# Two mixtures of experts on slots, with their results fetched by indirect DMA

### Which function is being tuned?

```python
# level 1 (T = 1024 tokens xt, E = 16 experts)
C = 2 * math.ceil(T / E)
m1 = m1 * (loc1 < C)                      # best expert of each token, if it has room
m2 = m2 * (loc2 < C)                      # second best
dispatch = d1 + d2                        # 0/1, (token, expert, slot)
combine = g1[:, None, None] * d1 + g2[:, None, None] * d2
xin = jnp.einsum('tec,td->ecd', dispatch, xt)
h = jnp.einsum('ecd,edf->ecf', xin, fc1_w) + fc1_b[:, None, :]
h = jax.nn.gelu(h, approximate=False)
eout = jnp.einsum('ecf,efd->ecd', h, fc2_w) + fc2_b[:, None, :]
...
# level 2 (8 experts), C = ceil(0.25 * T)
buf = buf.at[top1, s1].set(x, mode='drop')
buf = buf.at[top2, s2].set(x, mode='drop')
h = jax.nn.relu(jnp.einsum('ecd,edf->ecf', buf, w1) + b1[:, None, :])
y = (jnp.einsum('ecf,efd->ecd', h, w2) + b2[:, None, :]) * (1.0 - MOE_TOKEN_DROPOUT)
return g1[:, None] * y1 + g2[:, None] * y2   # y1, y2: a token's rows of y
```

### Which lines change?

One function, `gathered_experts`, takes the place of `dispatched_experts` and, in level 2, of `experts`. Each expert's tokens are gathered into slots by 0/1 products as before, now with 128 or 256 slots. The results of an expert's slots are stored in DRAM, and behind the last expert GpSimd starts, for each of the 8 tiles and each of a token's two choices, an indirect DMA that fetches the 128 rows of the tile's tokens; VectorE adds them to X with the gate of the choice. The row numbers and gates are worked out on VectorE from what the routing stage keeps. The loops over the experts are unrolled; level 1 has four weight buffers, level 2 two.

```diff
-    c["slot_number"] = np.broadcast_to(np.arange(P) + 1.0, (P, P))
+    c["slot_number"] = np.broadcast_to(np.arange(2 * P) + 1.0, (P, 2 * P))
+    c["first_row128"] = np.broadcast_to(np.arange(16) * 128.0, (P, 16))
+    c["first_row256"] = np.broadcast_to(np.arange(8) * 256.0, (P, 8))
...
+def gathered_experts(env, X, Y, onto, z, scale, shift, gates, gatesT, places, kept, capacity, y_dram, dram, b2,
+                     n_experts, hidden, func, times=1, ahead=2):
     PS = env.PS
     n_f = hidden // P
     cols = hidden + n_f * D + n_f
+    C = capacity
+    slot_tiles = C // P
+    gathered, all_back = env.gathered, times * 2 * LOADED
+    XIN, SLOTS_OUT, HIDDEN, B2, SPARE = 0, (1, 4), (2, 3), (5, 6), 7
+    chosen, numbers = kept
+    slots = [P, TILES, C]
+    full = [P, 2 * TILES, n_experts]
     with ExitStack() as s:
+        wt = [env.sb(s, f"expert{i}", [P, cols]) for i in range(ahead)]
+        slot_of = [env.sb(s, f"slot_of{i}", slots) for i in range(2)]
+        xinT = env.sb(s, "slots_inT", [P, C])
+        h = env.sb(s, "hidden", [P, n_f, C])
+        y = [env.sb(s, f"slots_out{i}", [P, slot_tiles, D]) for i in range(2)]
+        back = env.sb(s, "back", [P, 2, TILES, D])
...
+        loaded = [env.sem(s, f"expert_loaded{i}") for i in range(ahead)]
+        kept_out = [env.sem(s, f"y_stored{i}") for i in range(2)]
         norm = onto(s)
         with nc.Block() as block:
             @block.sync
             def _(sp):
+                for e in range(ahead):
+                    sp.dma_start(wt[e][:, :], dram[e, :, :]).then_inc(loaded[e], 16)
+                for e in range(n_experts):
+                    x = e % 2
+                    sp.wait_ge(S["y_ready"], e + 1)
+                    sp.dma_start(y_dram[e * C:(e + 1) * C, :].rearrange("(s p) d -> p s d", p=P), y[x][:, :, :]
+                                 ).then_inc(kept_out[x], 16)
+                    if e + ahead < n_experts:
+                        sp.wait_ge(S["fc2_done"], e + 1)
+                        sp.dma_start(wt[e % ahead][:, :], dram[e + ahead, :, :]).then_inc(loaded[e % ahead], 16)
             @block.tensor
             def _(pe):
+                def dispatch(e):
                     pe.wait_ge(S["slots_known"], e + 1)
                     for t in range(TILES):
+                        last = nc.tensor.matmul(PS[:, XIN, 0:C], z[:, t, :], slot_of[e % 2][:, t, :],
                                                 start=t == 0, stop=t == TILES - 1)
                     last.then_inc(S["xin_done"], 1)
                 for t in range(TILES):
+                    last = nc.tensor.matmul(PS[:, B2[t // 4], (t % 4) * P:(t % 4 + 1) * P],
                                             gatesT[0:n_experts, t * P:(t + 1) * P], b2[0:n_experts],
                                             start=True, stop=True)
                 last.then_inc(S["b2_done"], 1)
+                stay_busy(env, 6, SPARE)
+                dispatch(0)
+                for e in range(n_experts):
+                    x, w = e % 2, e % ahead
+                    pe.wait_ge(loaded[w], (e // ahead + 1) * LOADED)
+                    pe.wait_ge(S["xin_ready"], e + 1)
+                    for f in range(n_f):
+                        last = nc.tensor.matmul(PS[:, HIDDEN[f // 2], f % 2 * C:(f % 2 + 1) * C],
+                                                wt[w][:, f * P:(f + 1) * P], xinT[:, :], start=True, stop=True)
+                        if f % 2 == 1:
+                            last.then_inc(S["fc1_done"], 1)
+                    if e + 1 < n_experts:
+                        dispatch(e + 1)
+                    else:
+                        stay_busy(env, 4, SPARE)
+                    pe.wait_ge(S["hidden_ready"], e + 1)
+                    if e >= 2:
+                        pe.wait_ge(S["y_ready"], e - 1)
+                    for i in range(slot_tiles):
+                        for f in range(n_f):
+                            at = hidden + f * D
+                            last = nc.tensor.matmul(PS[:, SLOTS_OUT[x], i * D:(i + 1) * D], h[:, f, i * P:(i + 1) * P],
+                                                    wt[w][:, at:at + D], start=f == 0, stop=f == n_f - 1)
+                    last.then_inc(S["fc2_done"], 1)
+                stay_busy(env, 18, SPARE)
+                for t in range(TILES):
+                    pe.wait_ge(gathered[t], all_back)
+                    stay_busy(env, 5, SPARE)
                 norm.on_tensor(pe)
             @block.scalar
             def _(act):
+                for e in range(n_experts):
                     act.wait_ge(S["xin_done"], e + 1)
+                    nc.scalar.activation(xinT[:, :], PS[:, XIN, 0:C], ACT.Identity, bias=shift, scale=scale
                                          ).then_inc(S["xin_ready"], 1)
                     for f in range(n_f):
+                        if f % 2 == 0:
+                            act.wait_ge(S["fc1_done"], 2 * e + f // 2 + 1)
                         at = hidden + n_f * D + f
+                        nc.scalar.activation(h[:, f, :], PS[:, HIDDEN[f // 2], f % 2 * C:(f % 2 + 1) * C], func,
+                                             bias=wt[e % ahead][:, at:at + 1])
                     act.drain()
                     act.sem_inc(S["hidden_ready"], 1)
                 norm.on_scalar(act)
             @block.vector
             def _(dve):
+                def know_slots(e):
+                    nc.vector.tensor_tensor(slot_of[e % 2][:, :, :], places[:, :, e:e + 1].broadcast_to(slots),
+                                            over(env.c("slot_number")[:, 0:C], 1, slots), ALU.is_equal
                                             ).then_inc(S["slots_known"], 1)
+                def know_rows():
+                    hot = chosen[:, :, :, :].rearrange("p n t e -> p (n t) e")
+                    nc.vector.tensor_tensor(work[:, :, :], numbers[:, :, :], over(env.c(f"first_row{C}"), 1, full), ALU.add)
+                    dve.drain()
+                    nc.vector.tensor_tensor(work[:, :, :], work[:, :, :], hot, ALU.mult)
+                    dve.drain()
+                    nc.vector.tensor_reduce(row_sum[:, :], work[:, :, :], AX.X, ALU.add)
+                    dve.drain()
+                    nc.vector.tensor_scalar(row[:, :], row_sum[:, :], -1.0, 0.0, ALU.add, ALU.max
+                                            ).then_inc(S["rows_known"], 1)
+                    for n in range(2):
+                        nc.vector.tensor_tensor(work[:, n * TILES:(n + 1) * TILES, :], chosen[:, n, :, :], gates[:, :, :],
+                                                ALU.mult)
+                    dve.drain()
+                    nc.vector.tensor_reduce(gate[:, :], work[:, :, :], AX.X, ALU.add)
+
+                know_slots(0)
+                know_slots(1)
                 nc.vector.tensor_tensor(X[:, :, :], X[:, :, :], Y[:, :, :], ALU.add)
                 dve.drain()
                 dve.wait_ge(S["b2_done"], 1)
                 nc.vector.tensor_tensor(X[:, :, :], X[:, :, :],
+                                        PS[:, B2[0]:B2[1] + 1, :].rearrange("p h (t d) -> p (h t) d", t=4), ALU.add)
+                for e in range(n_experts):
+                    x = e % 2
+                    if e + 2 < n_experts:
+                        dve.wait_ge(S["xin_done"], e + 1)
+                        know_slots(e + 2)
+                    if e == 1:
+                        know_rows()
+                    if e >= 2:
+                        dve.wait_ge(kept_out[x], e // 2 * LOADED)
+                    dve.wait_ge(S["fc2_done"], e + 1)
+                    nc.vector.tensor_copy(y[x][:, :, :], PS[:, SLOTS_OUT[x], 0:slot_tiles * D].rearrange(
+                        "p (s d) -> p s d", d=D)).then_inc(S["y_ready"], 1)
                 dve.drain()
+                for i, tiles in enumerate(norm.pieces):
+                    for t in tiles:
+                        dve.wait_ge(gathered[t], all_back)
+                        for n in range(2):
+                            if n == 1:
+                                dve.drain()
+                            nc.vector.scalar_tensor_tensor(X[:, t, :], back[:, n, t, :],
+                                                           gate[:, n * TILES + t:n * TILES + t + 1], X[:, t, :],
+                                                           ALU.mult, ALU.add)
+                    if i + 1 < len(norm.pieces):
+                        norm.stats(dve, i)
+                norm.last_pieces(dve, len(norm.pieces) - 1)
             @block.gpsimd
             def _(pool):
+                pool.wait_ge(S["rows_known"], 1)
+                for x in range(2):
+                    pool.wait_ge(kept_out[x], n_experts // 2 * LOADED)
+                for t in range(TILES):
+                    for n in range(2):
+                        at = n * TILES + t
+                        nc.gpsimd.indirect_dma_start(back[:, n, t, :], None, y_dram[:, :],
```

(118 more changed lines are left out.)

### What does the profiler show before the change?

One profiled execution on the slowest core, in us unless ns is written; L12 is line 12 of the kernel. 1 busy time (PEld: TensorE's weight loads), 2 busy tenths in 40 slices (PEclk: granted clock), 3 DMA queues, 4 the chain that ended last, 5 costly groups with the idle time before them and its releaser, 6 DMA issues. The chain is left out here.

```text
span 1382.2 us, 47870 instructions
## 1 busy us (share of the span) xinstructions
PE 1234.8 (89%) x20817; PEld 906.8 (66%) x20817; DVE 708.4 (51%) x2265; ACT 510.0 (37%) x1371; POOL 131.9 (10%) x217
## 2 busy tenths in 40 slices
PE   6989877999888899889999999999877899987789
PEld 3767554877657899756766666666455577744566
DVE  3776575888775555423443334444556321346534
ACT  2444343666554333442222222221344134333233
POOL 2121101121100143200000000000000000000000
PEclk8999898999999899999999999999998899987889
DMA  7000000000000222000000000000023010000011
GB/s 287 2 1 2 1 3 1 2 2 2 2 2 2 64 90 82 10 3 5 5 4 5 4 5 4 4 5 4 1 48 79 31 46 30 15 1 2 2 39 38
DMA packets 8769, 32.23 MB, mean 23 GB/s; under 512 B 1073, under 2 KB 3121, under 8 KB 8322
## 3 DMA queue, kind: packets, MB, share of 16 engines
q1 hardware_dynamic: 8578, 29.41, 6.6%
HBM read 28.88 MB, written 0.53 MB: 21 GB/s over the span
## 5 line engine op out<-in xcount | busy, mean ns | idle before, releaser
L2155 PE MATMUL banks<-projected_ctx,probsT_spread 128*4 128x128 f32 x4096 | 132.8, 272 | 0.0
L2141 PE MATMUL banks<-scored_ctxT,h_spread 128*4 128x257 f32 x2048 | 125.9, 380 | 1.3 <-DVE h_spread L2259 0.7
L1024 ACT ACTIVATE probs<-banks,minus_top 128x257 f32<-128x257 f32 x192 | 88.9, 474 | 79.8 <-DVE minus_top L1057 79.8
L1744 ACT ACTIVATE hidden<-banks,expert 128x512 f32<-128x512 f32 x96 | 66.0, 687 | 126.0 <-PE banks L1715 125.7
L1764 DVE SCALAR_TENSOR_TENSOR X<-banks,gate_col,X 128x128 f32<-128x128 f32 x128 | 44.8, 350 | 129.8 <-PE banks L1727 124.5
L2155 PEld LDWEIGHTS banks<-projected_ctx,probsT_spread 128*4 128x4 f32 x4096 | 100.5, 87 | 7.2 <-issue 5.4
L431 POOL TENSOR_TENSOR rstd<-var_eps,constants 128x4 f32<-128x4 f32 (+3 forms) x29 | 30.3, 1045 | 742.0 <-DVE var_eps L400 742.0
L1715 PE MATMUL banks<-zT,expert 128*128 128x512 f32 x192 | 91.2, 628 | 3.2 <-DVE X L1771 3.2
L1727 PEld LDWEIGHTS banks<-expert,hidden 128*128 128x128 f32 x768 | 88.3, 192 | 7.9 <-issue 7.9
L1727 PE MATMUL banks<-expert,hidden 128*128 128x128 f32 x768 | 88.3, 275 | 0.0
L2141 PEld LDWEIGHTS banks<-scored_ctxT,h_spread 128*4 128x4 f32 x2048 | 54.3, 87 | 46.8 <-issue 7.5
(11 more groups left out here) (332 smaller groups left out, 2340.5 us busy)
## 6 DMA issues: line engine op xcount, KB each, us to landing
expert<-L1f_experts_dram SPq DMA_DIRECT2D x16, 514.0 KB, 3.3
ctxT<-ctxT_dram SPq DMA_DIRECT2D x1, 4112.0 KB, 14.9
expert<-L2f_experts_dram SPq DMA_DIRECT2D x8, 514.0 KB, 3.4
ctx_rows<-ctx_rows_dram SPq DMA_DIRECT2D x8, 480.0 KB
weights<-weights_dram SPq DMA_DIRECT2D x1, 3809.0 KB, 23.4
expert<-L3f_experts_dram SPq DMA_DIRECT2D x8, 257.0 KB, 2.7
constants<-constants_dram SPq DMA_DIRECT2D x1, 530.0 KB, 5.4
X<-x_dram SPq DMA_DIRECT2D x1, 512.0 KB, 4.5
```

What stands on the lines that cost most here:

```text
L1024: nc.scalar.activation(probs[k % 2][:, c, 0:KEYS], PS[:, bank_of(k, c), 0:KEYS], ACT.Exp, bias=ntop[k % 2][:, c:c + 1], accum_out=total[k ...
L1744: nc.scalar.activation(h[x][:, f, half * BANK:(half + 1) * BANK], PS[:, u % 4, :], func, bias=wt[x][:, hidden + n_f * D + f:hidden + n_f * ...
L2141: last = nc.tensor.matmul(PS[32 * j:32 * j + HALF, SCORES[x], 0:KEYS], hbd[x][:, j, i, :], keysT[:, 8 * j + HALF * x + i, :], start=i == 0 ...
L2155: last = nc.tensor.matmul(PS[32 * j:32 * j + HALF, CTX[x], 0:D], pT[x][:, c, j, i, :], rows[:, 8 * j + HALF * x + i, c, :], start=n == 0, ...
```

### How fast was the old version?

| | us |
|---|---|
| median of three runs | 1378.62 |
| lowest and highest | 1377.96, 1382.29 |
| the profiled execution's own time | 1383.97 |
| its span in the profile | 1382.2 |

### What did the forecast say?

Both mixtures were taken as bound by TensorE. Net gains of 17 us (38 - 26 + 5) and 27 us (53 - 26), less 2 us, gave 42 us: 1,336 us predicted, range 1,316 to 1,358.

### What happened to the run time?

The edit saved 3.8% of the run time.

The changed kernel took 1327.14 us as the median of four runs (1321.43 to 1331.02), against 1378.52 us for the kernel before: 51.4 us less, a ratio of 0.9618 with a 95% interval of 0.9577 to 0.966. The profiled execution took 1329.09 us, with a span of 1327.3 us.

A forecast was written before the change was run, and what follows sets the result against it.

The forecast's parts named there:

- Level 1, 3.57 us for each expert in place of 6.23: First mixture: without turning and sending back, fifteen expert steps fall from 6.23 to 3.57 us, about 38 us less.
- Level 2, 7.0 us for each expert in place of 14.0: Second mixture: layers on 256 slots take 3.5 us, dispatch 3.4; eight experts total 56 us, adjusted to 53 us saved.
- A tail of 26 us in each mixture: Behind the last expert: copy 0.5, store 2.3, 16 gathers at 1.3 us, 2 to land, 0.7 to add.
- The 5 us of sending back in level 1 that go: First mixture, behind the last expert: sending back, weighting and adding disappear, 5 us less.
- The strongest way to slower: Gathers in both tails: each waits for the previous landing, 3.0 us apiece, giving about 1,390 us; slower had chance 0.05.
- 2 us lost to added routing work and a lower clock behind the gathers: Both mixtures together: added routing work and a lower clock behind the gathers take 2 us off the gain.

### Why the forecast of faster held, and which of its terms was off

The forecast was 1,336 us, 42 us faster: 38 and 53 us of TensorE's work less in levels 1 and 2, a new tail of 26 us in each, 5 us of sending back that go in level 1, and 2 us lost. The kernel took 1327.14 us, 51.4 us faster. The main cause of the gain is that TensorE does far less work for each expert, and the tail of gathers behind the last expert gives about half of that back. From the start of each mixture to the end of its last expert the trace shows 37.6 and 55.5 us less, 93.1 in all, and tails of 25.8 and 26.1 us. With the change in level 1 alone the kernel was 23.6 us under before, with level 2 alone 32.0 us; the two mixtures together took 46.3 us less in the trace.

- **Level 1, 3.57 us for each expert in place of 6.23, worth 38 us.** Right. The trace shows 3.57 us, and from the first expert's first layer to the last one's second layer 56.7 us in place of 95.6: 38.9 us, less 1.2 us because the first expert starts later, 37.6 us. This rested on weights being there in time, which the forecast never priced. They were, because of the four buffers: with two, TensorE waited for loads of 3.7 us that could start only two experts ahead, and the kernel took 1339.4 us, 12.3 us of the gain lost.
- **Level 2, 7.0 us for each expert in place of 14.0, worth 53 us.** Right in the price of an expert, 6.97 us in the trace, and 2.5 us short in the sum: from the bias products to the end of the last expert it is 64.6 us in place of 120.2, 55.5 us less. The forecast says that the two layers "halve" to 3.5 us on 256 slots; its figure is a quarter of 14.0 us, as it should be for a quarter of the tokens. The 2.5 us more come for the most part from the first expert of before, which the forecast counted at the full clock: its first layer took 9.9 us at a granted clock of 0.70, where that of a later expert took 6.9.
- **A tail of 26 us in each mixture.** Right in sum, 25.8 and 26.1 us, and in part by luck: no row of the kernel before has a gather, so nothing stood behind the 1.3 us for each and the 2 us for the last to land. The trace shows 1.25 us and 2.0 us. In level 2 the 16 gathers took 19.8 us, 1.2 less than forecast, and copying, storing and starting the first gather 3.6 us, 0.8 more. With the gathers and additions of the second choice left out, 8 of 16 in each mixture, the kernel was 24.3 us faster, so the gathers lie on the path. The Trainium skill, page "DMA: Bandwidth & Descriptors", section "Anatomy of one DMA — SWDGE (gpsimd) path", gives a DMA that GpSimd issues a fixed cost of about 2.0 us plus its bytes at 436 GB/s; for 64 KB that is an estimate of 2.15 us, and the 2.7 us from issue to landing in this trace, which decides, is longer. By that rule the last landing, and with it the end of each tail, would come an estimated 0.5 us earlier than it did.
- **The 5 us of sending back in level 1 that go.** Right: it was 5.0 us from the last second layer to the finished X before.
- **The strongest way to slower, each gather waiting for the one before to land, 3.0 us apiece.** It did not come about: starts are 1.25 us apart while a landing takes 2.7 us, so two or three are under way at once.
- **2 us lost to added routing work and a lower clock behind the gathers.** This step failed, in its sign. The routing lost little: level 2 has two added steps on VectorE, 0.5 us, and level 1 none. The clock behind the first mixture is higher, not lower: the recurrence's first 64 products took 17.1 us before and 14.1 us after, and 14.1 us in all five kernels with gathers in level 1, against 17.1 and 15.7 us in the two without. The timeline of TensorE and then the stretches around that boundary show it (of a stretch: start and end, length, busy time by engine with TensorE's first, then granted clock, DMA share and GB/s). Before:

```profile
563.97 2.32 PE L245 MATMUL banks<-constants,same_place 128*128 128x512 bf16 x10
...
572.25 17.18 PE L2061 MATMUL banks<-ctxT,weights 128*128 128x257 f32 x64 [0.93 <-PEq L1832]
...
566.00:572.00 6.00, 2.48 (x10) 1.11 (x8) 4.40 (x24) 1.17 (x2) 2.59 (x3) 0.96 0.00 0
572.00:575.00 3.00, 2.75 (x7) 2.24 (x8) 2.47 (x15) 0.77 (x2) 0.00 (x0) 0.50 0.00 0
575.00:578.00 3.00, 3.00 (x9) 2.35 (x8) 0.45 (x1) 1.40 (x4) 0.00 (x0) 0.50 0.02 5
```

After (the 15 products are five of the change's fillers and the normalisation's ten):

```profile
546.99 3.41 PE L247 MATMUL banks<-constants,same_place 128*128 128x512 bf16 x15 [1.19 <-DMA back<-slots_out_L1f_,row]
...
552.98 14.15 PE L2058 MATMUL banks<-ctxT,weights 128*128 128x257 f32 x64 [0.93 <-PEq L1833]
...
547.00:553.00 6.00, 4.96 (x24) 2.49 (x24) 4.25 (x20) 1.17 (x2) 1.03 (x1) 1.00 0.00 0
553.00:556.00 3.00, 3.00 (x14) 2.63 (x15) 2.48 (x15) 2.07 (x6) 0.00 (x0) 1.00 0.01 5
```

Before, the normalisation's ten filling products ran early, from 564 us, while GpSimd was still adding the last results; TensorE then worked for 2.5 of the last 6 us, and the recurrence began at 0.50 of full speed. After, they stand behind the wait for the last gather, TensorE works for 5.0 of the last 6 us, and the recurrence begins at 1.00. That they were moved by the wait is read from the trace; no run moved them alone. The fillers that the change adds in its tail are not the reason: without them the recurrence's first products took 14.1 us too, and the kernel 1326.91 us, the same.

The sum was thus 9 us short: 44 us forecast for the mixtures against 46.3, 2 us of loss that were 3 us of gain at the start of the recurrence, and some 2 us beyond that which the runs do not settle. The stages that the change leaves alone differ by several us between traces: recurrence and attention of level 2, behind the first products, took 494.3 to 500.8 us, and level 3 up to its mixture 91.9 to 100.4 us. In the latter the cross attention right behind the second mixture took 44.3 us before and 40.3 us after, with a granted clock of 0.68 and 1.00 in its first 15.4 us. So the clock was not lower behind the second mixture either; but with 8 gathers in place of 16 it was 0.67 there, and what sets it stays open.

### What carries over to other kernels?

Where TensorE is the limit, each product with a 0/1 tile is paid in full: in level 1 bringing an expert's tokens into slots cost 1.79 us, and sending its results back the same way another 2.67 us with the turning of the tile. Rows fetched by their number take TensorE out of the way back. The fetch then costs a fixed tail, here 1.25 us for every 128 rows plus some 6 us for copy, store, landing and addition, and it pays when the products it spares are worth more; this tail is now the first thing to shorten, for instance by fewer and larger gathers, which was not tried. When the work for each expert halves, its weights have to come twice as fast: look at how early a load can start before giving the gain to the products alone.

### What did the runs show of the hardware?

- GpSimd issued an indirect DMA of 128 rows of 512 bytes every 1.25 us, 0.94 us of it busy, and did not wait for the landing, 2.7 us after the issue in the median.
- A load of 514 KB in the first mixture landed 3.7 us after its issue in the median, and the store of 64 KB 1.6 us; the store and the start of the first gather behind it cost 2.8 us after the copy in level 2.
- With no fillers TensorE stood idle for 25.2 us in the first tail and 25.4 us in the second, and its clock fell to 0.50. This cost nothing that the times show (1326.91 against 1327.14 us): behind ten filling products ahead of the recurrence, and eighteen ahead of level 3, the granted clock was 1.00 when the next stage began.
